# A graph network of four layers: a fifth column and the own rows' product in layer 1's loop, and another split of joined gathers in layer 2

## What was changed

Each round of layer 1's loop now puts five columns in order instead of four (275 of 416), and the fifth column's flags of tiles are made by VectorE alone. The products of the nodes' own rows (`h @ W1`) move from layer 1's tail into its loop, one block of nodes in each two rounds from round 5 on. The division by the count goes into the fill of the remaining product. 141 columns are scattered, 30 in layer 1 and 111 in layer 2, in groups of three. The bias adds that stood behind layer 2's products go between them. In layer 2, units 0 and 2 of each round join keys and values, and units 1 and 3 gather keys alone and later values alone.

```diff
--- before.py
+++ after.py
@@ -28,7 +28,7 @@
 NKEY = NB + 1
 UT = 2
 RING = 4
-ALONE = RING - 1
+JOINED = range(0, RING, 2)
 BOTH = RING - 1
 FW = HA // 2
 assert 2 * FW == HA and D <= FW
@@ -45,9 +45,12 @@
 assert EC % (2 * GROUP) == 0
 
 SRC_BEFORE_PICKS = 8 * 2 * GROUP
-PERM = NU
-GROUP_DST = 4
-DST_L1 = 15 * GROUP_DST
+PERM_IT = RING + 1
+PERM = NIT * PERM_IT
+GROUP_DST = 3
+DST_L1 = 10 * GROUP_DST
+OWN_FROM = 5
...
+        ps_own, ps_own_product = ps[:, 5, 0:2 * NR], ps[0:NR, 6, 0:D]
+        turned_own = turned_slots[:, 0]
...
@@ -902,7 +908,7 @@
         def _(act):
             def body(i):
                 for k in range(RING):
-                    column = bass.ds(i * RING + k, 1)
+                    column = bass.ds(i * PERM_IT + k, 1)
                     act.activation(tile_far[:, k % 2, :], iota[:], ACT.Square, bias=c["dst_tile"][:, column]).then_inc(tiles_far, 1)
                     act.wait_ge(lanes_flagged, at(i, RING, k + 1))
                     wait_for(act, permuted, at(i, RING, k + 1 - RING))
@@ -910,12 +916,45 @@
                         act.activation(lane_pieces[:, k, p, :], lane_flags[:, k, :], ACT.Copy, scale=c["dst_pieces"][:, p, column])
                     act.wait_ge(tiles_far, at(i, RING, k + 1))
                     act.activation(tile_flags[:, k, :], tile_far[:, k % 2, :], ACT.Relu, bias=1.0, scale=-1.0).then_inc(perm_ready, 1)
+                act.wait_ge(fifth_flagged, at(i, 1, 1))
+                wait_for(act, fifth_permuted, at(i, 1, 0))
+                for p in range(3):
+                    last = act.activation(lane_pieces[:, RING, p, :], lane_flags[:, RING, :], ACT.Copy,
+                                          scale=c["dst_pieces"][:, p, bass.ds(i * PERM_IT + RING, 1)])
+                last.then_inc(fifth_ready, 1)
             each_round(act, NIT, body)
+
+        def paired_rounds(eng, body):
+            body(0)
+            with eng.Fori(1, OWN_FROM) as i:
+                body(i)
+            with eng.Fori(0, NB) as n:
+                body(n * 2 + OWN_FROM, n, 0)
+                body(n * 2 + (OWN_FROM + 1), n, 1)
 
         @block.tensor
         def _(pe):
-            def body(i):
+            def turn_own(n):
+                pe.wait_ge(own_filled, at(n, 1, 1))
+                pe.wait_ge(own_taken, at(n, 1, 1))
+                for k in range(2):
+                    last = pe.transpose(ps_own[:, k * NR:(k + 1) * NR], slots[:, 0, k * 128:(k + 1) * 128],
+                                        ident[0:NR, 0:NR])
+                last.then_inc(own_turned, 1)
+
+            def multiply_own(n):
+                pe.wait_ge(own_taken, at(n, 1, 2))
+                pe.wait_ge(own_added, at(n, 1, 1))
+                for k in range(2):
+                    last = pe.matmul(ps_own_product, turned_own[:, k, :], w[:, 0, k, :], start=(k == 0), stop=(k == 1))
+                last.then_inc(own_multiplied, 1)
+
+            def body(i, n=None, half=None):
                 for k in range(RING):
+                    if half == 0 and k == 1:
+                        turn_own(n)
+                    if half == 1 and k == 1:
+                        multiply_own(n)
                     pe.wait_ge(sel_ready, at(i, RING, k + 1))
                     wait_for(pe, added, at(i, RING * UT, (k - 1) * UT))
                     pe.wait_ge(got[k], at(i, 16 * UT, 16 * UT))
@@ -927,10 +966,15 @@
                         last = pe.matmul(ps_perm, lane_pieces[:, k, p, :], tile_flags[:, k, :],
                                          start=(isinstance(i, int) and k + p == 0), stop=True, skip_group_check=True)
                     last.then_inc(permuted, 1)
-            each_round(pe, NIT, body)
+                pe.wait_ge(fifth_ready, at(i, 1, 1))
+                for p in range(3):
+                    last = pe.matmul(ps_perm, lane_pieces[:, RING, p, :], tile_flags[:, RING, :], start=False, stop=True, skip_group_check=True)
+                last.then_inc(fifth_permuted, 1)
+            for free in (own_taken, own_added):
+                pe.sem_inc(free, 1)
+            paired_rounds(pe, body)
             pe.wait_ge(added, NU * UT)
-            turn_and_multiply(pe, slots, ident, ps_turned, turned_slots, [w[:, 0]], ps_product, own)
-            pe.wait_ge(own[4], NB + TG)
+            pe.wait_ge(own_added, NB + 1)
             turn_and_multiply(pe, slots, ident, ps_turned, turned_slots, [w[:, 1]], ps_product, dense)
 
         @block.vector
@@ -954,31 +998,58 @@
 
             def flag_lanes(i, k):
                 wait_for(dve, perm_ready, at(i, RING, k + 1 - RING))
-                dve.tensor_scalar(lane_flags[:, k, :], iota[:, 0:128], c["dst_lane"][:, bass.ds(i * RING + k, 1)], None,
+                dve.tensor_scalar(lane_flags[:, k, :], iota[:, 0:128], c["dst_lane"][:, bass.ds(i * PERM_IT + k, 1)], None,
                                   ALU.is_equal).then_inc(lanes_flagged, 1)
 
-            def body(i):
+            def flag_fifth(i):
+                wait_for(dve, fifth_permuted, at(i, 1, 0))
+                column = bass.ds(i * PERM_IT + RING, 1)
+                dve.tensor_scalar(tile_flags[:, RING, :], iota[:], c["dst_tile"][:, column], 0.0, ALU.add, ALU.is_equal)
+                dve.tensor_scalar(lane_flags[:, RING, :], iota[:, 0:128], c["dst_lane"][:, column], None, ALU.is_equal).then_inc(fifth_flagged, 1)
+
+            def fill_own(n):
+                dve.wait_ge(h_loaded, 16)
+                dve.tensor_copy(slots[:, 0, :], h[:, bass.ds(n, 1), :].rearrange("p o d -> p (o d)")).then_inc(own_filled, 1)
+
+            def take_own(n):
+                dve.wait_ge(own_turned, at(n, 1, 1))
+                dve.tensor_copy(turned_own, ps_own.rearrange("p (k n) -> p k n", k=2)).then_inc(own_taken, 1)
+
+            def add_own(n):
+                dve.wait_ge(own_multiplied, at(n, 1, 1))
+                row = x[:, bass.ds(n, 1), :].rearrange("p o d -> p (o d)")
+                dve.tensor_tensor(row, row, ps_own_product, ALU.add).then_inc(own_added, 1)
+
+            def body(i, n=None, half=None):
                 buckets = load_buckets_before(nc, mybir.EngineType.DVE, c["bucket"][:, 0], i, 1)
                 for k in range(RING):
                     flag_lanes(i, k)
+                    if k == 2:
+                        flag_fifth(i)
+                    if half == 0 and k == 0:
+                        fill_own(n)
+                    if half == 0 and k == 3:
+                        take_own(n)
+                    if half == 1 and k == 3:
+                        add_own(n)
                     select(i, k, 2)
                     if k or not isinstance(i, int):
                         add_unit(dve, i, k - 1, acc, ps_sum[:, of_unit((k - 1) % 2), 0:D + 1], buckets[of_unit(k)], summed, added)
             select(0, 0, 0)
             select(0, 0, 1)
-            each_round(dve, NIT, body)
+            paired_rounds(dve, body)
             last_buckets = load_buckets(nc, mybir.EngineType.DVE, c["bucket"][:, 0], (NU - 1) * UT, UT)
             add_unit(dve, NIT, -1, acc, ps_sum[:, of_unit(1), 0:D + 1], last_buckets, summed, added)
             dve.wait_ge(permuted, NU)
+            dve.wait_ge(fifth_permuted, NIT)
             dve.tensor_copy(c["other"][:, 1].bitcast(F32), ps_perm)
             dve.wait_ge(added, NU * UT)
-            dve.wait_ge(h_loaded, 16)
-            feed_products(dve, lambda b, slot: dve.tensor_copy(slot, h[:, b, :]), add_to_x, slots, ps_turned, turned_slots, ps_product, own)
             total = stats[:, 0, :]
             step(dve.tensor_scalar(total, acc[:, :, D], 1.0, None, ALU.max))
             step(dve.reciprocal(total, total))
-            step(dve.tensor_tensor(acc[:, :, 0:D], acc[:, :, 0:D], wide(total), ALU.mult))
-            feed_products(dve, lambda b, slot: dve.tensor_copy(slot, acc[:, b, 0:D]), add_to_x, slots, ps_turned, turned_slots, ps_product, dense)
+            feed_products(dve, lambda b, slot: dve.tensor_scalar(slot, acc[:, bass.ds(b, 1), 0:D].rearrange("p o d -> p (o d)"),
+                                                                 total[:, bass.ds(b, 1)], None, ALU.mult),
+                          add_to_x, slots, ps_turned, turned_slots, ps_product, dense)
 
 
 def layer_2(nc, t, c, rec_dst):
@@ -1016,11 +1087,11 @@
         bias = sb("bias", [NR, 6, D])
         rel = sb("rel", [REL, HD])
         rel_wide = sb("rel_wide", [REL, H, HD])
-        rows = sb("rows", [128, ALONE, UT, 2 * D])
-        rows_alone = sb("rows_alone", [128, UT, D])
+        rows = sb("rows", [128, len(JOINED), UT, 2 * D])
+        rows_alone = sb("rows_alone", [128, len(JOINED), UT, D])
         k_at = unpacked[:, 1, :]
 
-        slots = rows[:].rearrange("p k j d -> p (k j) d")[0:NR, 0:TG, 0:D]
+        slots = rows[:].rearrange("p k j d -> p (k j d)")[0:NR, 0:TG * D].rearrange("p (j d) -> p j d", j=TG)
         sel = k_all[:, RING * UT:2 * RING * UT, :].rearrange("p (k j) d -> p k j d", k=RING)
```

(64 more changed lines are left out.)

## What the kernel has to compute

```python
h = jnp.maximum(_layernorm(x, axis=-1), 0.0)
# layer 1
agg = segment_sum(h[nbr], dst); cnt = segment_sum(ones, dst)
x = x + h @ W1.T + b1 + (agg / maximum(cnt, 1)) @ W2.T + b2
# layer 2, on h = relu(layernorm(x)), enh = h + 0.1 * query_emb
Q, K, V = enh @ Wq + bq, enh @ Wk + bk, enh @ Wv + bv
scores = einsum(Q[dst], K[src] + 0.2 * rel) / 8
w = segment_softmax(scores, dst)
msgs = where(deg > 0, segment_sum(w * V[src], dst), V)
x = x + layernorm(msgs @ Wo + bo + h) * gamma + beta
```

## The kernel as it stood

| what | us |
|---|---|
| median of three runs | 4214.99 |
| the profiled execution | 4218.32 |
| its span in the trace | 4216.5 |
| busy: TensorE / VectorE / ScalarE / GpSimd | 2711.3 / 2998.1 / 2115.8 / 2527.6 |
| layer 1's gathers (L185), busy over 440 | 416.6 |
| layer 2's gathers in the score loop (L1090), busy over 330 | 313.0 |
| layer 2's gathers in the value loop (L1407), busy over 110 | 106.9 |
| granted TensorE clock, mean | 0.864 of full speed |

### Profiler output for the unedited kernel

The page is one execution under the profiler, slowest core; times in us unless marked ns, Lnnn a source line. Parts: engine busy times, 40 slices in busy tenths (PEclk is TensorE's granted clock), DMA queues, the critical chain, the costliest instruction groups (busy, mean ns, idle before and its releaser), DMA issues. The chain is left out here.

```text
span 4216.5 us, 77358 instructions
## 1 busy us (share of the span) xinstructions
PE 2711.3 (64%) x12873; PEld 1845.2 (44%) x12874; DVE 2998.1 (71%) x8443; ACT 2115.8 (50%) x9848; POOL 2527.6 (60%) x2434
## 2 busy tenths in 40 slices
PE   0310566476666760999997577678857777756664
PEld 0210344233333550666665344455645655634442
DVE  6886444455555663888887888854369999987776
ACT  2000344377777100555554566512259999965553
POOL 1787777477777777666775222200057777757774
PEclk9955555599999985999999899988989999988887
DMA  1111100133333120787886455401267877854444
GB/s 69 32 14 20 32 2 2 45 104 105 105 105 105 20 61 26 230 240 233 242 242 183 119 151 156 124 20 62 62 184 228 231 230 230 229 132 139 139 139 112
DMA packets 259026, 516.73 MB, mean 123 GB/s; under 512 B 66947, under 2 KB 152170, under 8 KB 257965
## 3 DMA queue, kind: packets, MB, share of 16 engines
q0 software_dynamic: 137824, 358.62, 31.3%
q1 hardware_dynamic: 120970, 154.31, 11.6%
q10 hardware_dynamic: 170, 3.20, 0.2%
HBM read 422.88 MB, written 92.99 MB: 122 GB/s over the span
## 5 line engine op out<-in xcount | busy, mean ns | idle before, releaser
L250 POOL DMA_INDIRECT rec_src<-front_src_sorted,front_src_place x416 | 466.9, 1122 | 208.7 <-issue 128.8
L1790 ACT ACTIVATE l3b_hid<-l3b_hid 128x129 f32<-128x129 f32 x1760 | 519.9, 297 | 37.7 <-DVE l3b_hid L1852 33.1
L1815 PE MATMUL l3b_ps<-l_hid_src,l3b_sel_turned 126*128 x1760 | 442.4, 393 | 142.3 <-DVE l3b_hid L1846 142.1
L185 POOL DMA_INDIRECT l_rows<-tab_h,edge_others x440 | 416.6, 947 | 188.3 <-issue 131.3
L1771 POOL DMA_INDIRECT l3b_rows<-tab_dst,edge_others x330 | 372.3, 1128 | 129.0 <-issue 54.8
L1815 PEld LDWEIGHTS l3b_ps<-l_hid_src,l3b_sel_turned 126*128 126x128 f32 x1760 | 316.9, 190 | 231.0 <-issue 193.3
L1090 POOL DMA_INDIRECT l2a_rows<-tab_kv,edge_others x330 | 313.0, 949 | 163.8 <-issue 99.4
L1946 PE MATMUL l3c_ps<-l3c_weighted,l3c_sel 128*125 128x260 f32 x880 | 282.9, 465 | 171.8 <-DVE l3c_sel L241 75.9
L1915 POOL DMA_INDIRECT l3c_rows<-tab_both,l_feats_at x330 | 319.4, 968 | 101.4 <-issue 74.4
L923 PE MATMUL l_ps<-l_rows,l_sel 128*125 128x257 f32 x880 | 249.7, 407 | 172.3 <-DMA l_rows<-tab_h,edge_others 136.6
L1434 PE MATMUL l2c_ps<-l2c_weighted,l2c_sel 128*125 128x260 f32 x880 | 263.1, 429 | 120.8 <-DVE l_v L280 96.5
(11 more groups left out here) (364 smaller groups left out, 7475.6 us busy)
## 6 DMA issues: line engine op xcount, KB each, us to landing
v_edges<-l2a_rows SPq DMA_DIRECT2D x165, 256.0 KB
l2c_rows<-v_edges SPq DMA_DIRECT2D x165, 256.0 KB
feats_edges<-l3b_rows_both SPq DMA_DIRECT2D x55, 256.0 KB
l3c_rows<-feats_edges SPq DMA_DIRECT2D x55, 256.0 KB
tab_both<-l3a_both_out SPq DMA_DIRECT2D x5, 1889.6 KB
l_rows<-tab_h,edge_others POOLq DMA_INDIRECT x440, 2.7
rec_src<-front_src_sorted,front_src_place POOLq DMA_INDIRECT x416
tab_dst<-l3a_both_out POOLq DMA_DIRECT2D x5, 1259.8 KB, 25.5
```

Of the source, the lines that this page charges most:

```text
L185: pool.indirect_dma_start(rows(k, j), None, table, bass.IndirectOffsetOnAxis(ap=index[:, tile:tile + 1], axis=0)).then_inc(got[k], 16)
L250: pool.indirect_dma_start(rec, bass.IndirectOffsetOnAxis(ap=place[:, k:k + 1], axis=0), records[:, k, :], None).then_inc(group_done[n % 2] ...
L1790: last = act.activation(units, units, ACT.Copy, accum_out=score[:, bass.ds((i * RING + k) * UT + j, 1), hd])
L1815: last = pe.matmul(ps[:, 2 + 2 * j + half, 0:HA // 2], sel_turned[0:NR + 1, k, j, :], hid_src[:, bass.ds(buckets[k * UT + j], 1), half * ( ...
```

## Forecast, written ahead of the run

GpSimd's scatters were taken to bound the stretch between the gather loops, its gathers layer 1's loop, and TensorE (92% busy) the score loop. 4215 - 77 + 6 - 10 = 4134 us, range 4108 to 4166.

## Measured

The kernel now needs 2.6% less time.

The changed kernel took 4107.16 us (median of 4 runs, 4102.82 to 4109.47) against 4214.45 us: a ratio of 0.9742 with a 95% interval of 0.9725 to 0.9759.

What follows compares the result with a forecast made beforehand.

Steps and rivals of the forecast that it cites:

- The scatters: Between the gather loops of layers 1 and 2: GpSimd's scatters set the end, and the change takes off 77 us.
- the products and the scaling that left layer 1's tail: Layer 1's tail: VectorE's own products (1397.9 to 1432.6 us) and 6.8 us of scaling leave it, about 42 us.
- 25 scatters fewer in layer 2: Layer 2: 111 scatters instead of 136, at 1.39 us each, take off 35 us.
- The price of 1.39 us for one: Between the gather loops: GpSimd sends one scatter of edge records per 1.39 us, from 36 in 50 us.
- the 30 scatters: Layer 1's tail: the 30 scatters left there (42 us) just match the product that stays.
- Layer 1's loop: Gathers fill GpSimd, TensorE and ScalarE have room; 0.1 us lost per round, +6 us in all.
- 1.1 were assumed: Layer 1's loop: about 1.1 us of VectorE work added to each round of 9.9 us.
- the estimate of 92% with hand-overs: Layer 1's loop: VectorE, with bucket loads and added work, comes near 92% of the round, hand-overs on top.
- The feared pace of VectorE: Layer 1's loop: VectorE sets the pace, rounds grow 1.7 us, 55 rounds lose 94 us: 4232 us; chance of slower 0.03.
- Layer 2's score loop: A quarter of gathers halved, a third of spills gone; TensorE busy 92%, so of some 600 us only -10 us.
- Layer 2's value loop: It gets 110 more gathers, but GpSimd has room there: 0 us.

## Looking back

### Why the prediction was right and wrong

**The main cause of the outcome.** Of the 107 us, most came from 55 scatters of edge records fewer on GpSimd, whose chain between layer 1's last gather and the load of the ordered records sets when layer 2's score loop can start. That stretch fell from 301.9 to 227.9 us. With the fifth column alone left out, and so 196 scatters instead of 141, it went back to 293.5. The rest is layer 2's score loop, 600.7 to 564.3 us; with layer 2's part alone undone it took 597.4, and the whole took 0.9819 of the time of the kernel before, instead of 0.9742.

**The scatters: right (77 us forecast, 74.0 measured), with the parts misread.** The forecast put 42 us down to the products and the scaling that left layer 1's tail, and 35 to 25 scatters fewer in layer 2. With the own rows' products put back in the tail and 57 instead of 30 scatters beside them, the stretch was the same, 228.2 us: the tail's length is not a cost of its own, the scatters are. The price of 1.39 us for one, 36 in 50 us, was an average too. The steady pace is 1.26 us, and those 50 us held the last 3.6 us of a scatter that stood still behind VectorE, and two waits for scatters to land. Nor did the 30 scatters fill the tail that was left: GpSimd stood 15.6 us before layer 2's first scatter. So the parts are 55 x 1.26 = 69 us for the number, and 14.6 us for two long scatters that vanished (6.90 us during the scaling, 9.66 during the bias adds, each 0.95 in the normal case); longer waits between layers (15.6 us for 8.9) and for landed groups (12.3 for 6.5) gave 12.5 back. This makes 71; the last 3 us are not attributed. So it is partly luck that the sum came out so close: the forecast named neither the 14.6 us nor the 12.5 us, and they nearly cancel.

**Layer 1's loop: right in kind.** It was to lose 6 us, as GpSimd's gathers fill it and the others have room. It lost 2.0 us in the two traces (563.0 to 565.0 us from first to last gather; the four other traces with this whole loop have 564.9 to 565.4). VectorE's busy time grew from 319.99 to 361.07 us, 0.75 us per round where 1.1 were assumed. Its stand for the bucket loads stayed (1.81 to 2.33 us per round), and it still kept up: the estimate of 92% with hand-overs was no limit. The feared pace of VectorE did not appear.

**Layer 2's score loop: here the prediction failed, by a size.** The step was "TensorE is busy 92% there, so of some 600 us little is to be had: -10 us". The 92% was the row of one window of 100 us. From 1700 to 2300 us, nearly the whole loop, TensorE was busy for 564.35 us and idle for 35.7, and the loop became 36.4 us shorter: all of that idle time went. TensorE is now busy 450.00 of 450 us. The term of 10 us was mis-sized because the forecast took most of the idle time as out of reach without asking what TensorE waited for. By the waits of the trace before, from 1750 to 2250 us, it was the end of a chain: GpSimd waited for spilled buffers, VectorE for late rows, TensorE for VectorE.

```profile
POOL l2a_rows L1090 <- DMA v_edges<-l2a_rows: 40.1, 44, 2.1
...
PE l2a_ps L1142 <- DVE l2a_keys L1225: 24.8, 40, 1.4
...
DVE l2a_keys L1220 <- DMA l2a_rows<-tab_kv,edge_others: 22.7, 28, 1.5
```

With two joined units TensorE no longer waits for VectorE. Its own work in the trace before, about 564 us, is the floor that the loop has reached (564.3). With the 36 us above that floor in the place of the 10, the sum would have been 4108 us. A wide gather without its spill (587.1 us) and a spill without a wide gather (581.1) each brought back part of the loss (2033 and 2056 TensorE instructions in 450 us, against 2114 without either and 2009 with both); whether the bytes alone decide or two separate delays is open.

**Layer 2's value loop: 0 forecast, -9.4 us in the two traces.** The new form of the loop took 361.7 to 376.3 us in six traces, and the form with three joined units 373.3 and 369.1, so no gain or loss is established.

### What to carry to other kernels

Where one engine's chain of small DMAs ends a stage, count its instructions and take their steady pace from the timeline; work that leaves another engine's tail is worth only what it lets that chain do sooner. When the engine with the highest busy share still idles, add up its busy time over the whole stage as a floor, and ask which wait makes it idle, before calling the rest unattainable. Where GpSimd issues DMAs on the critical path, keep long VectorE operations and unbroken runs with both operands in SBUF, the core's on-chip memory, away from them, or break them up with other work. With 50 such adds in one run the stretch of the scatters grew by 9.6 us in the trace; the timed medians did not resolve it.

### What the runs showed of the hardware

A GpSimd scatter stood still while VectorE ran a long operation on two SBUF operands. The changed kernel's timeline, with VectorE's and GpSimd's rows side by side:

```profile
1455.44 6.83 DVE L146 TENSOR_TENSOR l_out<-x_nodes,l2a_stats 125x6400 f32<-125x6400 f32 x1
1456.45 6.65 POOL L253 DMA_INDIRECT rec_dst<-dst_sorted,dst_place  x1 [0.31 <-issue]
...
1462.65 6.83 DVE L1230 SCALAR_TENSOR_TENSOR l_out<-l_out,l2a_stats 125x6400 f32<-125x6400 f32 x1
1463.40 6.91 POOL L253 DMA_INDIRECT rec_dst<-dst_sorted,dst_place  x1 [0.30 <-issue]
```

A scatter that usually takes 0.95 us ended 0.8 us after VectorE's operation. The kernel before had the same behind its scaling, which ran for 6.83 us from 1433.13:

```profile
1433.88 6.90 POOL L250 DMA_INDIRECT rec_dst<-dst_sorted,dst_place  x1 [0.30 <-issue]
```

A run of VectorE operations with one SBUF operand did not do it. While the changed kernel took its statistics of the nodes, 25 operations in 8.26 us, the scatters kept their 0.95 or 0.96 us:

```profile
1444.99 8.26 DVE L138 BATCH_NORM_STATS2 l_score<-x_nodes 125x6 f32<-125x256 f32 x25 [1.15 <-PEq L116]
```

```profile
1446.88 0.96 POOL L253 DMA_INDIRECT rec_dst<-dst_sorted,dst_place  x1 [0.31 <-issue]
```

Fifty short adds back to back, each of 0.42 us with two SBUF operands, held one scatter as well (9.66 us in the kernel before, 12.22 with the adds put back in one run). In both traces the scatters ahead of it in the same run took at most 1.05 us, and the one held came after GpSimd had waited for earlier scatters to land. Why that one was held and not the others, these runs do not show. With the same adds between waits for products no scatter was held for long: from 1475 us on the longest took 1.22 us.

The Trainium skill, "SBUF — State Buffer", section "SBUF: two separate sides", says that VectorE and GpSimd share a pair of SBUF ports as an exclusive lock, which a VectorE operation with two SBUF inputs takes against a GpSimd operation that reads SBUF. The traces agree for the long operations: 6.65 to 6.91 us instead of 0.95.
